# Relation stage of a two-part graph network: three pair buffers, one unit bank, and one weighing per iteration in the bank of the gathered rows' sums

### What does this kernel compute?

```python
deg = segment_sum(ones, dst, N)
hw = einsum('nd,rdf->rnf', features, weight_r)        # 8 relations
msg = hw[etype, src] / deg[dst][:, None]
M = segment_sum(msg, dst, N)
updated = relu(0.2 * features + 0.8 * M)
x = x + where((deg > 0)[:, None], updated, features)
```

### What was edited?

In PSUM, the pair banks become three instead of two (two banks each), and the two unit banks become one. The window bank and the bank of the weighing become one bank: the gathered rows' sums use its first columns, the weighing its second half. The one-hot batches of VectorE go from two buffers to three. A weighing takes six units and comes once per iteration, at step 36, in place of two with three units each. The orders follow: the slices of a unit wait until VectorE has read the unit before from the same bank; the weighing waits until the window of the third group has been added; the fourth group of sums waits until ScalarE has placed the weighing. VectorE reads a unit after every even batch in place of every odd one, and makes the window's one-hots after the batches 1, 4, 7 and 10 in place of 2, 5, 8 and 11. `unit_sums` moves into the free end of another buffer. Declarations and counts that only follow are cut here.

```diff
 SLOTS = 4
 BATCH = 4
...
-WEIGH_UNITS = 3
+WEIGH_UNITS = 6
+DEPTH = 3
+PAIR_BANKS = 3
...
     NEW = WEIGH_UNITS * UNIT
-    GROUPS = z.ALL_UNITS // WEIGH_UNITS
-    PER = UNITS // WEIGH_UNITS
+    LAST = FIRST_UNITS * UNIT
+    WEIGH_STEP = STEPS - 3 * BATCH
     DCOL = z.STEP * SLOTS * GATHERS * z.ITERS + 2 * P
...
     with ExitStack() as ctx:
         sb = lambda n, s, t: ctx.enter_context(nc.sbuf_tensor(n, s, t))
...
         hot = ctx.enter_context(nc.sbuf_tensor("window_hot", [P, 2, GATHERS, WIN], F32R))
         rows = ctx.enter_context(nc.sbuf_tensor("gathered_rows", [P, SLOTS, GATHERS, 2 * z.D], F32))
         sums = general.sums[:, :]
-        low = m.src_index[:, 0:P * BATCH].bitcast(BF16).rearrange("p (k w j) -> p k w j", k=2, j=BATCH)
-        keys = general.hot[:, :, :].rearrange("p a b -> p (a b)")[:, 0:BATCH * z.PKEYS].bitcast(BF16)\
-                      .rearrange("p (k j w) -> p k j w", k=2, j=BATCH)
+        low = m.src_index[:, 0:DEPTH * P * BATCH // 2].bitcast(BF16).rearrange("p (k w j) -> p k w j", k=DEPTH, j=BATCH)
...
+                          .rearrange("p (k j w) -> p k j w", k=2, j=BATCH)
+        keys = [two_keys[:, 0], two_keys[:, 1],
+                m.tile_base[:, 0:BATCH * z.PKEYS // 2].bitcast(BF16).rearrange("p (j w) -> p j w", j=BATCH)]
...
-        unit_sums = m.src_index[:, P * BATCH:P * BATCH + 2 * WEIGH_UNITS * P].bitcast(F32).rearrange("p (u w) -> p u w", w=P)
+        unit_sums = m.pieces[:, z.NB * P:z.NB * P + 2 * WEIGH_UNITS * P].bitcast(F32)\
+                           .rearrange("p (u w) -> p u w", w=P)
...
-        window_bank = ctx.enter_context(nc.psum_tensor("window", [P, BANK], F32))
-        pair_bank = [ctx.enter_context(nc.psum_tensor(f"pair_bank{i}", [P, 2, BANK], F32)) for i in range(2)]
-        unit_bank = [general.turn, ctx.enter_context(nc.psum_tensor("unit_bank", [P, BANK], F32))]
-        tail_bank = general.acc
-        tb = [window_bank, unit_bank[1]]
+        pair_bank = [ctx.enter_context(nc.psum_tensor(f"pair_bank{i}", [P, 2, BANK], F32)) for i in range(PAIR_BANKS)]
+        unit_bank, window_bank = general.turn, general.acc
+        tb = [window_bank, unit_bank]
...
         def evacuate(copy, n):
             unit, q = divmod(n, UNIT_PAIRS)
             out = a_buf[unit % 3][:, :, 2 * z.R * q:2 * z.R * (q + 1)].rearrange("p k (c r) -> p c k r", c=2)
-            return copy(out, pair_bank[n % 2][:, :, 0:z.KEYS].rearrange("p c (k r) -> p c k r", r=z.R))
+            return copy(out, pair_bank[n % PAIR_BANKS][:, :, 0:z.KEYS].rearrange("p c (k r) -> p c k r", r=z.R))
         with nc.Block() as block:
...
                             a.wait_ge(unit_used, UNITS * i + (n // UNIT_PAIRS - 2))
                         evacuate(a.copy, n).then_inc(by_act, 1)
-                    def place(i, v):
-                        a.wait_ge(weighted, PER * i + (v + 2))
-                        a.copy(sums[0:z.D, bass.ds(NEW * PER * i + (DCOL + NEW * v), NEW)],
-                               tail_bank[0:z.D, 0:NEW]).then_inc(dense_placed, 1)
+                    def place(i, width):
+                        a.wait_ge(weighted, i + 2)
+                        a.copy(sums[0:z.D, bass.ds(NEW * i + DCOL, width)],
+                               window_bank[0:z.D, BANK // 2:BANK // 2 + width]).then_inc(dense_placed, 1)
                     for n in range(FIRST):
...
                         for s in range(STEPS):
...
-                            if s % (STEPS // PER) == 2 * BATCH + 7:
-                                place(i, s // (STEPS // PER))
-                    place(z.ITERS, 0)
+                            if s == WEIGH_STEP:
+                                place(i, NEW)
+                    place(z.ITERS, LAST)
...
                      .then_inc(dense_placed, 1)
...
                 with v.Else():
                     def batch(i, n):
-                        if not isinstance(i, int) or n >= 2:
-                            v.wait_ge(pair_made, STEPS * i + BATCH * (n - 1))
+                        if not isinstance(i, int) or n >= DEPTH:
+                            v.wait_ge(pair_made, STEPS * i + BATCH * (n - DEPTH + 1))
                         at = STEPS * i + (z.PB // 2 + BATCH * n)
-                        v.tensor_tensor(low[:, n % 2, :, :], m.iota_low[:, :, 0:BATCH],
+                        v.tensor_tensor(low[:, n % DEPTH, :, :], m.iota_low[:, :, 0:BATCH],
                                         bcast(m.pair_low[:, bass.ds(at, BATCH)], 1, [P, P, BATCH]), ALU.is_equal)
                         for j in range(BATCH):
-                            ins = v.tensor_scalar(keys[:, n % 2, j, :], m.iota_pair[:, :],
+                            ins = v.tensor_scalar(keys[n % DEPTH][:, j, :], m.iota_pair[:, :],
                                                   m.pair_key[:, bass.ds(at + j, 1)], None, ALU.is_equal)
...
                     def window_hots(i, k):
                         v.wait_ge(used, SLOTS * i + (k + 1))
...
                     def take_unit(i, u):
                         v.wait_ge(unit_used, UNITS * i + (u + 1))
-                        v.wait_ge(weighted, PER * i + (u // WEIGH_UNITS))
-                        v.tensor_scalar(unit_sums[:, u % (2 * WEIGH_UNITS), :], unit_bank[u % 2][:, 0:P],
+                        v.wait_ge(weighted, i + 1)
+                        v.tensor_scalar(unit_sums[:, u, :], unit_bank[:, 0:P],
...
                     for n in range(FIRST // BATCH):
...
-                    v.wait_ge(weighted, 1)
-                    window_hots(0, 0)
...
                     with v.Fori(0, z.ITERS) as i:
                         for j in range(STEPS // BATCH):
...
                             batch(i, FIRST // BATCH + j)
-                            if j % 2 == 1:
-                                take_unit(i, (j + 1) // 2)
+                            if j % 2 == 0:
+                                take_unit(i, j // 2)
+                            if j % 3 == 1:
+                                window_hots(i, j // 3)
                             if j % 3 == 2:
-                                window_hots(i, j // 3 + 1)
                                 add_window(i, j // 3)
...
-                    for u in (1, 2):
+                    for n in range(FIRST // BATCH, FIRST // BATCH + DEPTH):
...
+                    for u in range(FIRST_UNITS):
                         take_unit(z.ITERS, u)
...
                         if n % BATCH == 0:
                             t.wait_ge(batch_made, STEPS // BATCH * i + (n // BATCH + 1))
-                        if n >= 2:
-                            wait_copies(i, n - 1)
+                        if n >= PAIR_BANKS:
+                            wait_copies(i, n - PAIR_BANKS + 1)
                         for c in range(2):
-                            mm = t.matmul(pair_bank[n % 2][:, c, 0:z.KEYS], low[:, n // BATCH % 2, :, n % BATCH],
-                                          keys[:, n // BATCH % 2, n % BATCH, c * z.KEYS:(c + 1) * z.KEYS],
+                            mm = t.matmul(pair_bank[n % PAIR_BANKS][:, c, 0:z.KEYS], low[:, n // BATCH % DEPTH, :, n % BATCH],
+                                          keys[n // BATCH % DEPTH][:, n % BATCH, c * z.KEYS:(c + 1) * z.KEYS],
                                           start=True, stop=True)
                         mm.then_inc(pair_made, 1)
...
                         u, q = divmod(n, UNIT_PAIRS)
                         if q == 0:
                             wait_copies(i, UNIT_PAIRS * (u + 1))
-                            if u >= 2:
-                                t.wait_ge(unit_taken, UNITS * i + (u - 1))
+                            if u >= 1:
+                                t.wait_ge(unit_taken, UNITS * i + u)
                         for k in slice_of(z, q):
-                            mm = t.matmul(unit_bank[u % 2][:, 0:P], m.halves[:, k, :, :].rearrange("p k f -> p (k f)"),
+                            mm = t.matmul(unit_bank[:, 0:P], m.halves[:, k, :, :].rearrange("p k f -> p (k f)"),
                                           a_buf[u % 3][:, k, :], start=(k == 0), stop=(k == z.NB - 1))
                         if q == UNIT_PAIRS - 1:
                             mm.then_inc(unit_used, 1)
...
                     def sum_group(i, k):
                         t.wait_ge(added, SLOTS * i + (k + 2))
                         t.nop(nofuse=True)
+                        if k == SLOTS - 1:
+                            t.wait_ge(dense_placed, i + 2)
+                            t.nop(nofuse=True)
                         t.matmul(window_bank[:, 0:span], zero16[0:1, 0:P], zero16[0:1, 0:span],
                                  start=True, stop=False)
                         t.wait_ge(hot_ready, SLOTS * i + (k + 1))
...
                                           hot[:, k % 2, j, :], start=False, stop=(j == GATHERS - 1))
                         mm.then_inc(used, 1)
-                    def weigh(i, v):
```

(71 more changed lines are left out.)

### What did one profiled run look like?

The page is one execution under the profiler, slowest core; times in us unless marked ns, Lnnn a source line. Parts: engine busy times, 40 slices in busy tenths (PEclk is TensorE's granted clock), DMA queues, the critical chain, the costliest instruction groups (busy, mean ns, idle before and its releaser), DMA issues. The chain is left out here.

```text
span 2694.5 us, 67659 instructions
## 1 busy us (share of the span) xinstructions
PE 2371.1 (88%) x21879; PEld 1882.4 (70%) x21879; DVE 1704.0 (63%) x4979; ACT 1643.6 (61%) x2433; POOL 1061.4 (39%) x1003
## 2 busy tenths in 40 slices
PE   0358888888879988998797999999999999999997
PEld 0245555555579987998435788788778878787886
DVE  8589999999931122002646666666666666666664
ACT  0069999999920002000236888888888788888874
POOL 3710000000000020002105777777777777777771
PEclk9879999999989987998558999999999999999997
DMA  5413333333379956996162111111111111111111
GB/s 171 142 77 137 137 131 131 131 138 136 131 297 362 351 198 231 356 366 232 68 270 90 49 49 49 49 49 49 49 49 49 49 49 49 49 49 49 49 49 32
DMA packets 101302, 346.77 MB, mean 129 GB/s; under 512 B 28132, under 2 KB 53524, under 8 KB 88724
## 3 DMA queue, kind: packets, MB, share of 16 engines
q1 hardware_dynamic: 65848, 280.36, 27.4%
q0 software_dynamic: 32384, 64.09, 9.1%
q10 hardware_dynamic: 3036, 1.93, 0.3%
HBM read 237.91 MB, written 120.60 MB: 133 GB/s over the span
## 5 line engine op out<-in xcount | busy, mean ns | idle before, releaser
L1463 POOL DMA_INDIRECT gathered_rows<-relation_rows,row_index x896 | 930.7, 1039 | 410.4 <-issue 410.4
L1582 PE MATMUL pair_bank<-general_hot_relation,src_index 128*128 128x392 bf16 x2736 | 710.7, 342 | 13.6 <-DVE general_hot_relation L1488 12.4
L1488 DVE TENSOR_SCALAR general_hot_relation<-iota_pair,pair_keys 128x784 bf16<-128x784 f16 x1368 | 496.2, 425 | 0.0
L1160 POOL DMA_INDIRECT pair_got<-pair_rows,pair_row x44 | 47.4, 1078 | 1100.6 <-SPq L1035 1087.8
L951 PE MATMUL sums<-parts,a_in 128*128 128x193 bf16 x4802 | 427.5, 251 | 36.2 <-DMA a_in<-adjacency 33.0
L951 PEld LDWEIGHTS sums<-parts,a_in 128*128 128x128 bf16 x4802 | 418.7, 142 | 45.3 <-DMA a_in<-adjacency 19.8
L619 DVE TENSOR_SCALAR key_hot_buf<-iota_keys,edge_fields_in 128x147 bf16<-128x147 f16 (+2 forms) x2107 | 433.8, 273 | 0.0
L1398 ACT CAST edge_fields_in<-pair_bank 128x784 f16<-128x784 f32 x456 | 337.5, 816 | 152.9 <-PE pair_bank L1582 152.8
L1485 DVE TENSOR_TENSOR src_index<-iota_low,pair_low 128x512 bf16<-128x512 bf16 x342 | 144.4, 422 | 415.1 <-PE pair_bank L1582 408.2
L1398 ACT CAST s<-pair_bank 128x784 f16<-128x784 f32 x456 | 337.6, 816 | 77.3 <-PE pair_bank L1582 77.3
L659 PE MATMUL pair<-key_hot_buf,low_hot_buf 128*128 128x392 bf16 (+2 forms) x2352 | 362.5, 288 | 15.3 <-issue 5.5
(11 more groups left out here) (233 smaller groups left out, 2806.0 us busy)
## 6 DMA issues: line engine op xcount, KB each, us to landing
a_in<-adjacency SPq DMA_DIRECT2D x98, 1568.0 KB, 8.6
adjacency<-a_buf SPq DMA_DIRECT2D x98, 784.0 KB, 3.3
relation_rows<-tab SPq DMA_DIRECT2D x7, 2048.0 KB, 6.6
gathered_rows<-relation_rows,row_index POOLq DMA_INDIRECT x896
relation_rows<-tab SPq DMA_DIRECT2D x7, 1536.0 KB, 5.3
edge_rows<-edge_fields SPq DMA_DIRECT2D x2, 3144.0 KB, 18.8
pair_rows<-edge_fields SPq DMA_DIRECT2D x2, 2820.0 KB, 18.3
out<-s SPq DMA_DIRECT2D x1, 1536.0 KB
```

What stands on the lines that cost most here:

```text
L1463: g.indirect_dma_start(rows[:, k, j, :], None, table, bass.IndirectOffsetOnAxis(ap=m.row_index[:, at:at + 1], axis=0)).then_inc(rows_in[k] ...
L1488: ins = v.tensor_scalar(keys[:, n % 2, j, :], m.iota_pair[:, :], m.pair_key[:, bass.ds(at + j, 1)], None, ALU.is_equal)
L1582: mm = t.matmul(pair_bank[n % 2][:, c, 0:z.KEYS], low[:, n // BATCH % 2, :, n % BATCH], keys[:, n // BATCH % 2, n % BATCH, c * z.KEYS:(c + ...
```

### How fast was the old version?

| what | value |
|---|---|
| median of three runs | 2698.54 us (2696.07 to 2699.34) |
| profiled execution, its own time | 2696.39 us |
| its span in the profile | 2694.5 us, granted clock 0.94 |
| busy in the span: TensorE, weight loads, VectorE, ScalarE, GpSimd | 88%, 70%, 63%, 61%, 39% |
| lines in the chain that ended last: L1582 (pairs), L1595 (slices), L1609 (sums), L1620 (weighing) | 20%, 18%, 4%, 3% |
| gathers of the relation stage (L1463): count, mean, busy | 896, 1039 ns, 930.7 us |
| one batch on VectorE: L1485 once, L1488 four times | 422 ns, 425 ns each |
| one copy on ScalarE (L1398) | 816 ns |

### What did the forecast say?

The prediction took GpSimd's gathers to bound the relation stage at 42.4 us an iteration in place of 42.96, above TensorE's 41.6. That gave 16 us over 28 iterations: 2682 us, range 2655 to 2706.

### Faster or slower?

Slower: a run takes 0.62% more time than it did.

The changed kernel took 2713.88 us (median of four runs, 2713.76 to 2715.48) against 2697.31 us for the kernel before beside it: ratio 1.0062, 95% interval 1.0046 to 1.0078. It is 17 us slower. The profiled span grew from 2694.5 to 2713.6 us; the granted clock in the loop, 2000 to 2100 us, is 1.00 in both, TensorE's upper level of 2.4 GHz.

A forecast was written before the change was run, and what follows sets the result against it.

The forecast's parts named there:

- The one weighing: In TensorE's sum per relation-stage iteration: one weighing counted at 1.55 us, the other one gone.
- The pace of a step: TensorE in the relation stage: a step right after a pause takes 0.64 us; 48 x 0.645 us counted per iteration.
- The third pair buffer: Lets ScalarE copy through TensorE's pauses; ScalarE's 34.6 us an iteration then lies below TensorE's own 37.4 us.
- The wait for the unit bank: Each of six units waits until VectorE has read the one before: 0.7 us each, 4.2 us together.
- GpSimd as a limit: Relation-stage gathers, 32 an iteration, do not allow TensorE's whole gain; 42.4 us taken as pace, 39.8 us at their shortest.
- The other side: Unit-bank wait of 1.1 us a unit: iteration 44.0 us, kernel about 28 us later, 2727 us; slower given 0.22.
- The forecast's own 41.6 us for TensorE: TensorE's need per relation-stage iteration: 37.4 us of work and 4.2 us of unit-bank waits, 1.4 us less than before.

### Why was the prediction wrong?

**The main cause.** The one unit bank makes TensorE wait for VectorE's read at each of the six units of an iteration, 3.12 us together, and that is more than the third pair buffer gave back, 2.4 us. With the first slice of each unit used one step later, so that another build hides the wait (the late slice from here on), the kernel took 2683.97 us, 30 us less than the changed kernel's 2713.88 and 12 less than the kernel before; its first iterations took 41.11 us in place of 43.51. With the single bank alone put into the kernel before, it took 2758.33 us, 62 us more than that kernel's 2695.96 beside it.

**The sum, term by term, for one iteration on TensorE.** Forty-two steps of 0.667 us and six with a seventh slice of 0.733 us are 32.4 us; four groups of sums of 1.22 us are 4.9 us; the weighing is 3.0 us after and 2 x 1.64 = 3.3 us before. That makes 40.6 us of work before and 40.3 after. Before, 42.96 - 40.6 = 2.4 us went into waits for ScalarE; after, those are gone and 3.12 us of unit waits are there, 43.4 us of the 43.51 measured. Over 28 iterations the 0.55 us are 15 of the 17 us. The 2.4 us are a subtraction: they are 0.05 us a step, and the list of waits of the kernel before (1440 to 2620 us) puts only 0.7 us down to ScalarE in all. That they were waits for ScalarE rests on the runs with two and three pair buffers, below. The deeper one-hot batches and VectorE's new order were not tried alone; in the same list TensorE waits for a batch of one-hots only once, 2.0 us.

**The one weighing (failed, the largest miss).** The prediction let one weighing of six units cost the 1.55 us of one of three units, and so counted 1.55 us saved. It adds 3.02 us to its step: 16 matmuls of 96 columns in float32 last 2.99 us where 16 of 48 columns last 1.62. In the kernel before, a slice started at 2001.12 us, a group of sums and a weighing followed, and the next pair started at 2004.31:

```profile
2001.12 0.50 PE L1595 MATMUL general_turn_relation<-s,parts 128*128 128x128 f16 x6
```

Without 0.33 us for the slice and 1.22 for the group, 1.64 of the 3.19 us are the weighing's. The time went nearly with the columns, not with the 16 weight loads, so joining two weighings saved 0.26 us. Missed: 1.5 us an iteration, 41 us over the loop, more than the whole gain that was forecast for TensorE.

**The pace of a step (failed).** The prediction took 0.64 us for a step without waits from the starts of two weight loads. The matmuls of the same two steps in the kernel before start 0.69 us apart:

```profile
2004.31 0.52 PE L1582 MATMUL pair_bank<-general_hot_relation,src_index 128*128 128x392 bf16 x2
...
2005.00 0.49 PE L1582 MATMUL pair_bank<-general_hot_relation,src_index 128*128 128x392 bf16 x2
```

The first of the two loads starts with its matmuls (2004.31 us), the second 0.05 us ahead of them (2004.95), so the loads' starts lie closer together than the steps. Without waits a step takes 0.667 us in the changed kernel, and one of eight 0.733. This missed 1.4 us an iteration (32.4 against 31.0), and made the waits for ScalarE look like 4.0 us an iteration (42.96 - 37.4 - 1.55) where they were 2.4.

**The third pair buffer (right in kind).** ScalarE no longer sets the pace. Back to two buffers, the changed kernel took 2734.96 us, 21 us more; with the late slice, two buffers took 2718.23 us and three 2683.97, and in an iteration 43.74 us against 41.11 before GpSimd held it.

**The wait for the unit bank (right in kind, too large).** 0.7 us a unit was estimated, 0.52 us was measured (0.39 to 0.73). 0.39 us is the least: the last slice must end, VectorE reads for 0.34 us, TensorE is told. The rest is what VectorE works on first: at the longest wait it was still on a batch of one-hots, begun at 2015.36 us, when the last slice ended at 2016.29, and it read the bank at 2016.78. The Trainium skill's page "PSUM — Partial Sum Buffer", section "PSUM bank collisions raise a hardware error", says that one engine must not write a bank while another reads it in the same partitions, at other columns too; so two units side by side in the one bank would not lift the wait. The trace agrees that the kernel keeps to it: VectorE's read ends at 2017.12 us, the next unit's slices start at 2017.18. What a collision does no run here shows.

**GpSimd as a limit (wrong for this kernel, right one step on).** GpSimd was taken to hold the iteration at 42.4 us. In the changed kernel its last gather starts 20 us ahead of the last sum, and TensorE waited for VectorE, not for rows. But with the late slice TensorE waited for gathered rows 25 times, 33.6 us in all, and an iteration stood at 42.70 us where TensorE alone takes 41.11, as the first iterations of that run show: its 40.3 us of work and the 0.8 us that are left of the unit waits. GpSimd's gathers came one every 1.34 us there too, 42.8 us for 32, so the 42.4 us were some 0.4 us too low.

**The other side.** The slower outcome named, 2727 us, has the right wait in it. It was priced at 1.1 us a unit, on a base of 37.4 us; it is 0.52 us on 40.3. That its 44.0 us an iteration comes near the measured 43.51 is luck: waits twice too large stand on work 2.9 us too small. The forecast's own 41.6 us for TensorE becomes 43.5 by 1.5 us for the weighing and 1.4 for the steps, less 1.1 for the unit waits, and 0.1 that lies beside these terms.

### What carries over to other kernels?

Before a buffer is given up to deepen another, write down for each engine the work alone, and the waits as the rest; a deeper buffer can give back only the rest (here 2.4 us), and the single one that pays for it costs a full handover each time it turns around (here 0.39 us at least, six times). If a bank must be single, put other work of the same engine between the last use and the next: one build of a pair in between was worth 30 us here, until the gathers set the pace. And before two matmuls are joined to save their fixed cost, compare rows of two widths: if the time goes with the columns, joining saves little (here 0.26 us of 3.3).

### What did the runs show of the hardware?

A float32 weighing of eight products went from 1.62 to 2.99 us as its columns doubled from 48 to 96, with the granted clock at 1.00 in both.

A gather on GpSimd takes 0.94 us by itself and was mostly longer, up to nearly twice as long, where it started while VectorE made the window's one-hots, here in the changed kernel's timeline:

```profile
2020.02 1.21 DVE L1510 TENSOR_TENSOR window_hot<-iota_row,in_window 128x1024 fp32r<-128x1024 f32 x1
...
2020.55 1.50 POOL L1466 DMA_INDIRECT gathered_rows<-relation_rows,row_index  x1 [0.30 <-issue]
...
2023.69 0.94 POOL L1466 DMA_INDIRECT gathered_rows<-relation_rows,row_index  x1 [0.30 <-issue]
...
2040.06 1.21 DVE L1510 TENSOR_TENSOR window_hot<-iota_row,in_window 128x1024 fp32r<-128x1024 f32 x1
...
2040.25 1.83 POOL L1466 DMA_INDIRECT gathered_rows<-relation_rows,row_index  x1 [0.30 <-issue]
```

Over this run's stage the gathers that started while VectorE was idle lasted 0.94 us on average, the 135 that started while it made the window's one-hots 1.43 us, from 0.94 to 1.84.

The Trainium skill's page "SBUF — State Buffer", section "SBUF: two separate sides", tells that VectorE and GpSimd share one pair of ports and that GpSimd can be kept from writing its descriptors while VectorE holds it. The rows agree with it in kind, with 0.56 and 0.89 us more than 0.94; no run here took VectorE's work away to show it.
